# Four chained transformer layers on one core: loads, set-up, norm ends and the written-out order set anew

**Trace summary.** One profiled execution on the slowest core, in us unless ns is written; L12 is line 12 of the kernel. 1 busy time (PEld: TensorE's weight loads), 2 busy tenths in 40 slices (PEclk: granted clock), 3 DMA queues, 4 the chain that ended last, 5 costly groups with the idle time before them and its releaser, 6 DMA issues.

```text
span 2474.4 us, 73708 instructions
## 1 busy us (share of the span) xinstructions
PE 2360.6 (95%) x30305; PEld 1973.4 (80%) x30305; DVE 1563.5 (63%) x3463; ACT 1376.2 (56%) x3366; POOL 837.5 (34%) x1412
## 2 busy tenths in 40 slices
PE   6989999999988999999998999999999899999998
PEld 4768888888767888888876788888887678888887
DVE  3887754445888775444688876444478886644446
ACT  2545666555555565555555556655555455665555
POOL 1345322223235532222333543222233454312232
PEclk9999999999999999999999999999999999999999
DMA  7000000000100000000010000000001000000000
GB/s 273 9 2 2 3 2 2 1 1 8 43 7 2 3 3 2 2 1 1 17 36 4 2 3 3 2 1 1 1 23 32 2 2 3 2 2 1 1 1 19
DMA packets 23790, 32.50 MB, mean 13 GB/s; under 512 B 2304, under 2 KB 22176, under 8 KB 23328
## 3 DMA queue, kind: packets, MB, share of 16 engines
q1 hardware_dynamic: 23456, 27.78, 3.4%
HBM read 23.57 MB, written 4.19 MB: 11 GB/s over the span
## 4 chain that ended last, share of the span: by engine, by line
PE 83%; issue 5%; POOL 5%; DVE 4%; SPq 2%; ACT 1%; DMA 0%; POOLq 0%; DVEq 0%; ACTq 0%
PE M L542 48%; PE SC L711 14%; PE M L548 9%; PE M L745 5%; PE SC L727 3%; PE M L762 2%; POOL Kx L1229 2%; PE SC L586 2%; SPq L470 1%; DVE nmax L1111 1%; POOL Y L1255 1%; POOL rstd L1261 1%; DVE Kx L1090 0%; POOL q L1216 0%; DVE stats L1178 0%
## 5 line engine op out<-in xcount | busy, mean ns | idle before, releaser
L542 PE MATMUL M<-XT,W 128*128 128x128 f32 x4096 | 532.1, 280 | 17.9 <-ACT XT L827 17.9
L542 PEld LDWEIGHTS M<-XT,W 128*128 128x128 f32 x4096 | 492.5, 193 | 48.9 <-ACT XT L827 22.7
L1261 POOL TENSOR_TENSOR rstd<-rstd,half 128x1 f32<-128x1 f32 x256 | 182.3, 712 | 821.7 <-DVE rstd L1182 820.0
L1229 POOL TENSOR_SCALAR Kx<-K,own,k_ones 128x128 f32<-128x128 f32 x640 | 285.9, 461 | 488.7 <-PE SC L711 259.3
L1111 DVE TENSOR_REDUCE nmax<-SC 128x8 f32<-128x1024 f32 x320 | 390.2, 1219 | 96.1 <-PE SC L711 95.4
L711 PE MATMUL SC<-Kx,Qx 32*128 32x128 f32 x5120 | 366.3, 281 | 19.1 <-DVE nmax L1111 7.5
L711 PEld LDWEIGHTS SC<-Kx,Qx 32*128 32x128 f32 x5120 | 317.4, 187 | 79.5 <-issue 68.4
L711 PE MATMUL SC<-Qx,Kx 32*128 32x128 f32 x5120 | 372.1, 283 | 0.0
L900 ACT ACTIVATE Pr<-SC 128x1024 f32<-128x1024 f32 x256 | 262.0, 1024 | 115.0 <-PE SC L711 114.3
L711 PEld LDWEIGHTS SC<-Qx,Kx 32*128 32x128 f32 x5120 | 311.0, 186 | 2.6 <-issue 2.1
L870 ACT ACTIVATE Qx<-M,q_bias,q_scale 128x128 f32<-128x128 f32 x640 | 240.8, 459 | 64.5 <-PE M L542 64.4
(11 more groups left out here) (128 smaller groups left out, 4009.0 us busy)
## 6 DMA issues: line engine op xcount, KB each, us to landing
X<-x SPq DMA_DIRECT2D x32, 128.0 KB, 2.2
c_in<-ctx_in SPq DMA_DIRECT2D x32, 128.0 KB, 2.2
out<-X SPq DMA_DIRECT2D x32, 128.0 KB, 1.7
RV<-row_vec SPq DMA_DIRECT2D x1, 2304.0 KB, 13.7
W<-w_k SPq DMA_DIRECT2D x5, 256.0 KB, 10.3
W<-w_q SPq DMA_DIRECT2D x5, 256.0 KB, 13.6
W<-w_v SPq DMA_DIRECT2D x5, 256.0 KB, 8.2
W<-w_f SPq DMA_DIRECT2D x1, 1024.0 KB, 8.8
```

What stands on the lines that cost most here:

```text
L542: last = pe.matmul(dst, a, b, start=(k == 0), stop=(k == len(lhsTs) - 1))
L1229: last = pool.tensor_scalar(kx[:, half_of, c * P:(c + 1) * P], k[:, c * P:(c + 1) * P], own[:, half_of:half_of + 1], k_ones[:, half_of, c: ...
L1261: pool.tensor_tensor(r[:, :], r[:, :], half[:, :], ALU.pow).then_inc(rstd_done, 1)
```

**Old kernel.**

- time, median of 3 runs (lowest to highest): 2475.16 us (2474.7 to 2475.32)
- profiled execution: its time, its span: 2476.2 us, 2474.4 us
- mean granted clock of PE: 0.997
- busy: PE, PEld, DVE, ACT, POOL: 2360.6, 1973.4, 1563.5, 1376.2, 837.5 us
- chain that ended last: PE, issue, POOL, DVE, SPq, ACT: 83%, 5%, 5%, 4%, 2%, 1%

**Reference program.**

```
attention 0: self, causal, 16 heads of 16, length mask, no output weight     norm ln0
attention 1: cross on the context, length mask, no output weight             norm ln1
  feed-forward f0, g0 (256 wide, relu)                                       norm lnf
attention 2: self, 16 heads of 16, given mask, biases, output weight o2      norm ln2
attention 3: cross, per-sequence mask, output weight o3                      norm ln3
  feed-forward f1, g1 (1024 wide, gelu)                                      norm lnh
attention 4: cross, 16 heads of 64 ("wide"), output weight o4                norm ln4
attention 5: cross, 16 heads of 16, output weight o5                         norm ln5
norm(y) = (y - mean) / sqrt(var + eps) * gamma + beta
```

**Patch.**

1. Loads: k0 and q0 go right behind x of sequence 0, ahead of the biases and masks. Contexts, the other weights and the late rows become items of SP's ordered list: a weight every 0.55 slot from -2.3, the late rows at 1.6, context b two slots ahead of its slot.
2. The mask tables (`make_tables` on PE, `keep_tables` on ACT) are made behind the first step of each list, which is the first transpose. PE's wait for `ready_dve` goes to the first use of the fourth tile.
3. The ends of the norms behind attention 1 and its feed-forward block (ln1 and lnf) go from DVE to ACT as X = xc * rstd, without beta. Their betas are folded into what reads X, by a one-time set-up in slots 9 to 12 (steps BT, BC, BV, wide bias): into the column biases f0, q2, k2, and the rows v2 and o2; for the residual of the feed-forward block POOL adds ln1b to g0_seen, one instruction more for each sequence.
4. The V bias of attention 4 is multiplied through o4 once and added to row o4, so PVW leaves with one ACT instruction.
5. All offsets are new. `absmax` gets a buffer for each lane.

```diff
-NARROW = dict(XT=-1.2, SM=-1.27, K=-0.92, Q=-0.86, L=-0.4, V=0.3, CT=0.4, MT=0.86, PV=2.66, E1=3.2, E2=3.54,
+NARROW = dict(XT=-1.22, SM=-1.27, K=-0.92, Q=-0.86, L=-0.4, V=0.3, CT=0.32, MT=0.86, PV=2.66, E1=3.2, E2=3.56,
...
-OWN = {0: dict(max=-0.05, rXT=-0.09, V=0.44, q0=-0.88, residual=3.1, exp=0.13, rE1=-0.03, keys=-1.23, rPV=0.08, K=-1.19,
-               rV=0.01, MT=0.98, rK=-0.04, rMT=-0.06, rQ=0.01, XT=-1.34, L=-0.48, PV=2.62, seen0=-1.22, Q=-0.61, LN=3.34,
-               LNe=0.31, rL=0.09, seen1=3.81),
-       1: dict(rL=-0.07, rE1=-0.16, L=-0.55, rXF=-0.14, MT=1.22, F2=4.77, V=0.32, XF=4.37, XT=-1.35, q0=-0.74, rV=-0.05,
-               K=-0.94, rF1=0.07, rF2=0.03, keys=-0.99, rPV=0.15, max=-0.07, E1=3.16, Q=-0.88, PV=2.68, SM=-1.49,
-               LNe=0.4, rXT=0.21, exp=0.21, F1=4.58, residual=3.08, rQ=-0.01, LN=3.36, LNf=0.11),
+OWN = {0: dict(max=0.09, rXT=-0.07, V=0.44, q0=-0.67, residual=3.23, exp=0.06, rE1=0.09, keys=-1.37, rPV=0.23, K=-1.19,
+               rV=-0.04, MT=1.42, rK=-0.04, rMT=-0.16, rQ=-0.03, XT=-1.45, L=-0.44, PV=2.82, seen0=-1.26, Q=-0.58,
+               CT=0.66, LN=3.34, LNe=0.38, rL=0.07, seen1=3.85, E1=3.04, rCT=0.19),
+       1: dict(rL=0.11, rE1=0.02, L=-0.53, rXF=-0.1, MT=1.28, F2=4.93, V=0.28, XF=4.37, XT=-1.34, q0=-0.68, K=-0.79,
+               rF1=0.07, rF2=-0.05, keys=-0.67, rPV=-0.1, max=0.14, E1=3.06, Q=-0.84, rMT=0.13, PV=2.88, SM=-1.3,
+               LNe=0.29, rXT=-0.01, exp=0.13, F1=4.54, residual=3.06, rQ=-0.09, LN=3.55, LNf=0.09, rK=-0.13, rCT=0.42),
...
+SETUP = {"ln1b": ("BT", "ln1b"), "f0": ("BC", "f0"), "lnfb": ("BT", "lnfb"), "q2": ("BC", "q2"), "k2": ("BC", "k2"),
+         "v2": ("BV", "v2"), "wide bias": ("wide bias", "v4"), "o4": ("BV", "o4")}
+SETUP_AT = [(9.13, "ln1b"), (9.43, "f0"), (10.13, "lnfb"), (10.43, "q2"), (10.73, "k2"), (11.13, "v2"),
+            (11.63, "wide bias"), (11.93, "o4")]
+def scaled_by_act(norm):
+    return att(norm[1]) == 1
...
-        put("DVE", at + end, "LN end", what, n)
+        if scaled_by_act((what, n)):
+            put("ACT", at + end, "LN end", what, n)
+        else:
+            put("DVE", at + end, "LN end", what, n)
...
+    for i, (name, _n) in enumerate(WEIGHTS[3:]):
+        put("SP", -2.3 + 0.55 * i, "weight", name)
+    put("SP", 1.6, "late rows", 0)
...
-        put("SP", slot(b, 0) - 1.5 if b >= 2 else -9, "c", b)
+        put("SP", slot(b, 0) - 2.0, "context", b)
...
             load_x(0)
+            load_weight("k0")
+            load_weight("q0")
             sp.dma_start(CB[:, :], col_bias[:, :]).then_inc(cols_in, 16)
             sp.dma_start(Pr[1][:, 0:P].bitcast(I32), mask_ss[:, :]).then_inc(masks_in, 16)
             sp.dma_start(Pr[2][0:BATCH, 0:P].bitcast(I32), mask_bs[:, :]).then_inc(all_masks_in, 16)
-            for name in ("k0", "q0", "v0"):
-                load_weight(name)
+            load_weight("v0")
...
-            for b in range(2):
-                sp.dma_start(c_in[b][:, :], ctx_in[b, :, :]).then_inc(c_loaded[b], 16)
...
-            for name, _n in WEIGHTS[3:8]:
-                load_weight(name)
...
-            for name, _n in WEIGHTS[8:]:
-                load_weight(name)
             once(ready_dve, 1)
...
+                elif kind == "context":
+                    if b >= 2:
+                        sp.wait_ge(tile_full, done("tile", ("CT", b - 2)))
+                    load_context(b)
...
+                if i >= TILES - 1:
+                    once(ready_dve, 1)
...
-            pe.wait_ge(ready_dve, 1)
-            for it in ORDER["PE"]:
+            for step, it in enumerate(ORDER["PE"]):
+                if step == 1:
+                    make_tables()
...
+                elif kind == "BC":
+                    once(w_in[name], 16)
+                    evicted(("BT", "ln1b" if name == "f0" else "lnfb"))
+                    for j in range(KC):
+                        last = product(tile_of(it)[:, j:j + 1], [weight(name, k, j * P, (j + 1) * P) for k in range(KC)],
+                                       [beta_t("ln1b" if name == "f0" else "lnfb", k)[:, 0:1] for k in range(KC)])
...
+                        by_tokens(it, "v2", [beta_t("lnfb", k) for k in range(KC)], D)
+                        by_tokens(it, "o4", split(Qw, 4) + split(H, 4), D)
...
+                elif kind == "BT":
+                    at = {"ln1b": 0, "lnfb": D}[it[1]]
+                    dve.tensor_copy(Kw[:, at:at + D], tile_of(it)[:, 0:D]).then_inc(tile_dve, 1)
...
+                        last = dve.tensor_tensor(CB[:, at:at + KC], tile_of(it)[:, 0:KC], CB[:, at:at + KC], ALU.add)
+                    last.then_inc(tile_dve, 1)
+                    dve.wait_ge(tile_dve, done("tile_dve", it))
+                    dve.sem_inc(bias_folded, 1)
+                elif kind == "wide bias":
+                    at = CB_AT["v4"]
+                    dve.tensor_copy(chunks(Qw[:, :]), CB[:, at:at + 4].unsqueeze(2).to_broadcast([P, 4, P]))
...
+                    dve.tensor_tensor(r, tile_of(it)[:, 0:D], r, ALU.add).then_inc(tile_dve, 1)
...
+                elif kind == "LN end":
+                    act.wait_ge(centred, done("norm", key))
+                    act.wait_ge(rstd_done, done("norm", key))
+                    act.activation(X[lane(batch(n))][:, :], on_ring(xc, "norm", key)[:, :], ACT.Copy,
+                                   scale=on_ring(rstd, "norm", key)[:, 0:1]).then_inc(normed_act, 1)
...
-                    if kind == "PV":
-                        last = act.activation(o[:, :], tile_of(it)[:, :], ACT.Copy)
-                    else:
-                        for t in range(4):
-                            last = act.activation(o[:, t * P:(t + 1) * P], tile_of(it)[:, t * P:(t + 1) * P],
-                                                  ACT.Identity, bias=bias("v4", 4 * (it[1] % 2) + t))
-                    last.then_inc(tile_act, 1)
+                    act.activation(o[:, :], tile_of(it)[:, :], ACT.Copy).then_inc(tile_act, 1)
...
+                    if i >= 2 and scaled_by_act(INDEX["norm"][i - 2]):
+                        once(normed_act, done("norm_act", INDEX["norm"][i - 2]))
...
+                        pool.tensor_tensor(g0_seen[:, :], g0_seen[:, :], row("ln1b"), ALU.add).then_inc(g0_half, 1)
```

More of the change, by code:

```diff
@@ L223, in make_orders @@
             norm(n + o["F2"] + o["LNf"], o["LNe"], "ff", n)
+    for i, (name, _n) in enumerate(WEIGHTS[3:]):
+        put("SP", -2.3 + 0.55 * i, "weight", name)
+    put("SP", 1.6, "late rows", 0)
+    for at, name in SETUP_AT:
+        if name == "wide bias":
+            put("DVE", at, *SETUP[name])
+        else:
+            tile(at, "DVE", 0.03, *SETUP[name])
     for at, parts in steps.items():
@@ L288 @@
     "norm_end": [it[1:] for it in pick("DVE", {"LN end"})],
+    "norm_act": [it[1:] for it in pick("ACT", {"LN end"})],
     "add": [it[1:] for it in pick("POOL", {"add"})],
@@ L296 @@
 BANK_BEFORE = score_bank_users()
-assert INDEX["norm"] == INDEX["rstd"] == INDEX["norm_end"] and INDEX["length"] == INDEX["q0"]
+assert INDEX["norm"] == INDEX["rstd"] and INDEX["length"] == INDEX["q0"]
+assert INDEX["norm_end"] == [key for key in INDEX["norm"] if not scaled_by_act(key)]
+assert INDEX["norm_act"] == [key for key in INDEX["norm"] if scaled_by_act(key)]
 assert INDEX["narrow"] == INDEX["keys"] == INDEX["e1"]
@@ L314 @@
 XT_LAST = last_on_pe()
+FOLDED = {it[1]: i + 1 for i, it in enumerate(pick("DVE", {"BC"}))}
 def place_probabilities(count):
@@ L506, in _ @@
                 elif kind == "store":
-                    sp.wait_ge(normed, done("norm", ("att", slot(b, 5))))
+                    sp.wait_ge(normed, done("norm_end", ("att", slot(b, 5))))
                     sp.dma_start(out[b, :, :], X[lane(b)][:, :]).then_inc(stored[lane(b)], 16)
@@ L637, in _ @@
                     _, j, b = it
-                    if j == 0:
+                    once(ready_act, 1)
+                    key = XT_AFTER[j] and (XT_AFTER[j][0], slot(b, XT_AFTER[j][1]))
+                    if key is None:
                         pe.wait_ge(x_loaded[lane(b)], 16 * (b // LANES + 1))
-                    else:
-                        what, a = XT_AFTER[j]
-                        pe.wait_ge(normed, done("norm", (what, slot(b, a))))
+                    elif scaled_by_act(key):
+                        pe.wait_ge(normed_act, done("norm_act", key))
+                    else:
+                        pe.wait_ge(normed, done("norm_end", key))
                     turn(tile_of(it), X[lane(b)], KC).then_inc(tile_full, 1)
```

158 lines of the change are left out of this document (108 added, 50 removed).

**After the run.** The kernel now needs 2.8% less time.

The changed kernel takes 2406.37 us (median of 4 runs, 2403.9 to 2409.18) against 2475.12 before on the same chip: ratio 0.9723 (95% interval 0.9706 to 0.974), 68.7 us less. The forecast was 2429 us, range 2392 to 2468: the sign and the range held, the size was a third too small. The profiled execution took 2405.55 us, its span is 2403.8, 70.6 shorter than before.

A forecast was written before the change was run, and what follows sets the result against it. PE, 95% busy, was taken as the bound, with only its idle gaps to win: 2476.2 - 3.4 (start) - 12.1 (context 2) + 7 (set-up) - 38 (offsets) = 2429.7, less 1.04 for the median, said as 2429 us; range 2392 to 2468.

The forecast's parts named there:

- The start: Before the first scores: POOL's first q starts at 13.15 instead of 16.60 us, 3.4 us gained, bounds 1.0 and 5.1.
- Context 2: Round 0: PE's 9.60 us wait for this load and the lower clock behind it go, 12.1 us gained, bounds 9.6 to 12.1.
- Set-up: Slots 9 to 12 of round 0: one-time folding of biases costs 7 us, bounds 2 and 14.
- Norm ends: Attention 1: 64 instructions move from DVE to ACT; neither engine is full, so 0 us.
- B: Rival, 0.09: slower, ACT stands at norm ends waiting for POOL; at 0.5 us each 2499 us; decides from 0.13 us each.
- POOL's add: Feed-forward residual of attention 1: 32 extra instructions on half-busy POOL, 24.1 us of work, cost 0.
- wide V bias: Attention 4: 256 ACT instructions become 64; PE has little idle time there, so 0, at most -2.3 us over four rounds.
- Offsets, attentions 0, 1 and 5: New step order fills PE's waits: 3.0 in attention 0, 3.6 and 2.0 in 1, 0.9 around 5; 9.5 us a round.
- 86.9 if every gap goes: Upper bound on the new offsets' gain: all PE idle time of four rounds, 21.72 us each.
- A: Rival, 0.18: PE's waits only change names, to keys, maxima and DVE; rounds keep 608 us, 2466.7 us in all.
- C: Rival, 0.08: every PE gap of the rounds goes, 2380 us; by the skill's weight-load share 2369.
- D: Rival, 0.05: the second context still comes late because early loads fill the queues whatever their order; 2441 us.

The follow-up runs named there:

- the three tries at the remaining gaps: Changed kernel with, one at a time, POOL's token mask earlier, PE's token product behind the product with V, one DVE instruction less: 2413.58, 2408.22, 2408.38 us.
- the second try: Changed kernel with PE's token-mask product (SM) of attention 1 moved behind the product with V, from -1.3 to -1.1: 2408.22 us.

**Why the prediction came out as it did.**

**The start.** Forecast -3.4 us on the first q, measured -2.6 (13.99). The masks came 2.17 us later, not 1.65, and the bound of 5.1 "if the masks are not delayed" is near what the old list of loads gave (4.8, the first q at 11.80): k0 and q0 ahead of the masks lost. The first maximum gained 5.2, 2.6 more than q, since the 24 products shown behind q took 2.22 us and not 4.15; the forecast had taken PE's pace as it was.

**Context 2.** Forecast -12.1 (9.6 to 12.1); undoing the loads cost 11.0, with the earlier start in it, and slot 2 is 12.9 shorter. The size is right, and nothing else waits for a load.

**Set-up.** Forecast +7, measured +6.0 in the later order. It is not a constant: under the old offsets it cost 10.3 against the later rounds of the same kernel.

**Norm ends.** Forecast 0, measured some -2.4 us a round. "Neither engine is full" was no reason: with the ends on DVE slot 6 of attention 1 ran at DVE's pace. B had the direction wrong.

**POOL's add and the wide V bias.** Forecast 0 and 0. The bias edit is 0 in attention 4. The add was not tried by itself. The offsets alone, without it and with the ends on DVE too, leave attention 1 at 78.60 us, where the kernel with the ends back on DVE takes 79.73; so it may cost 1.1 us a round, and the ends may give that much less. That is open.

**Offsets, attentions 0, 1 and 5.** Forecast -9.5 us a round; measured -4.1 in attention 0, -6.4 in attention 1 (2.0 of it the norm ends') and -1.5 in attention 5, together -12.0. Inside attention 1 two errors cancel: the first four slots gave 2.0 of the 3.6 expected (9.25 us in the second and third, not 8.9), since the loop through Kx, the maximum and E1 holds them; the next three gave 4.6 instead of 2.0, since PE fills them.

**The step that failed** is the sentence "Relief of ACT or DVE where PE has no gap is worth nothing; the change is judged by these gaps", as the bound on what the order can do. Attentions 2 and 3 gave 2.6 and 1.1 us a round without a gap to give (attention 4 took back 0.2). The rounds' term was forecast at -38 and measured at -58.6. Visible gaps fell from 21.7 to 11.1 us a round, 10.6 with the norm ends' share, close to my 9.5; the other 5.0 were inside what the profile calls busy: by the starts of the products, 3.4 at passages between whole-array and part-array products and in what takes their place, and 1.6 of waits under modelled ends. That the passages are the cause is argued from their price and number, not shown by a run. So the mechanism was right for the gaps, its size for them was close, and the bound "86.9 if every gap goes" was not one.

**The rivals.** A is refuted by the rounds of 592.5 us, but its mechanism is what the three tries at the remaining gaps met. Of C: PE's gaps are half gone, not all. The Trainium skill's rule on which C leaned ("Perfetto Trace Analysis", section "Identifying the Most-Contended Engine") did not give its 2369 (2368 with the 1.0 that the other sums take off for the median), as the weight-load share rose from 72% and 71% to 77% in both attentions, not to 84%; but that matmul busy time is a poor measure is what attentions 2 and 3 show, and it is the part that I should have taken. D is refuted by slot 2.

**What was to show it.** First transpose near 4 us (4.04), no new gaps in attentions 2 to 5, no wait for a context, clock 1.00 from 45 to 60, q below 12 (9.2) and XT below 8 (none) came so. Rounds of 598 and a first q near 13 did not (592.5, 13.99). DVE is at 96% in the slot of attention 0 shown above, but at 87% over the stage (66.63 of 76.20), not above 90.

No version tried has a lower median than the kernel after.

**What to carry to other kernels.**

A busy engine is not an engine at its floor: count PE's passages between whole-array and part-array products (0.23 to 0.28 us out and back here), read the idle column of the weight loads, and let products of one form stand together. In lists that are worked in order, price a moved step by its new neighbours, each of which can wait in its place, and test it by that one number; 0.02 slot was worth 78 us here. Taking the largest wait away gains nothing while another loop through the same slot is as long, so find the loop first and relieve an engine inside it.

**What was not expected of the hardware.**

A wait of 2.21 us on PE, once a slot, brought a granted clock of 0.87 over one slot, and busy time from 9.95 to 11.43 us, and left it at 1.00 in another. The 2.1 us that PE waits for q at most in the kernel before lie at the start; in its round 1 no wait for q is over 1.2 us, and the stages read 1.00 throughout. One such fall costs some 1.5 us: in the second try it makes the difference between 77.61 us of attention 1 and 79.10.

The second whole-array product behind a part-array one is late too, 213 ns in place of 112 (165 for a transpose), so that a passage is not over with its first product.

At the start the clock column is not to be trusted by itself. The window from 20 to 25 us of the kernel before reads 1.00, and its 16 scores take the 2.08 us that they take at 0.50 in the kernel after:

```profile
20.00:25.00 5.00, 5.00 (x36) 4.11 (x36) 2.11 (x5) 0.38 (x1) 1.73 (x4) 1.00 0.96 372
```

With the tables first the window from 15 to 20 us reads 1.00 too, and its products with W take 421 ns, where those of the kernel after take 292 in that window. When PE goes to its higher level, and falls back, differs between executions: the windows of 5 us from 15 to 35 us read 0.95, 0.50, 0.87 and 1.00 in the kernel after, and 0.56, 0.76, 0.92 and 0.74 with the wide product left by four instructions, which starts in the same way.
